# Front's queries and keys projected once for all 16 heads, and their rows spread over the partitions by 24 DMAs inside SBUF

## The chip, the core and the metric

The kernel runs on one core of one Trainium2 chip. The core has five engines that run side by side and meet only at semaphores: TensorE (PE) for matrix products, VectorE (DVE), ScalarE (ACT) and GpSimd (POOL) for elementwise work, and SyncE (SP), which here only issues DMAs. PE writes to PSUM, which GpSimd cannot read; the other data lie in SBUF, a memory of 128 partitions. The metric is the time of one execution on the device in microseconds (us).

## The reference, cut to what matters

Sixteen sequences of 512 tokens with 128 features pass four stages. The change is in the first of them, attention A with 16 heads of 8 dimensions.

```
x: (16, 512, 128)
x = x + attn_a(layernorm(x))     # this is what the change touches
x = x + ffn(layernorm(x))
x = x + attn_b(layernorm(x))     # 16 heads of 64, norms on q and k, two null keys, ALiBi, causal
x = x + ffn(layernorm(x))

def attn_a(x):
    qkv = (x @ Wqkv).reshape(b, s, 3, 16, 8)
    q, k, v = qkv[:, :, 0], qkv[:, :, 1], qkv[:, :, 2]
    att = einsum('bshd,bthd->bhst', q, k) / sqrt(8)
    # kept: the last 128 keys up to the query, and every 64th key before it
    att = softmax(where(sparse_mask, att, -inf))
    return einsum('bhst,bthd->bshd', att, v).reshape(b, s, 128) @ Wproj
```

## The kernel before, in words

**Five streams of steps.** For each sequence (0 to 15) there are five streams: F (front: attention A and the first feed-forward), P (projections, norms and splits for attention B), Z (peaks of attention B's scores, null keys, turns and output products, second feed-forward), S (scores of B and their exponentials) and V (weights times values, one step per head). Each stream is a list of numbered steps, and each engine has a function per stream that does its share of a step. The table `WEAVE` holds for each engine a string of letters that is repeated once per sequence; each letter takes the next step of its stream. `LAG` holds how many steps of each stream pass before its sequence 0 begins. The two tables together are the order of instructions on each engine; `woven` turns them into the list. In the steady state an engine works on F of sequence s, P of s - 1 and Z, S and V of s - 2 in one period.

**What F does at the start.** `xh_a` and `xl_a` are the high and low halves (both float16) of the normalised and transposed input, features on partitions. Products in which one operand would need more than float16 are made by `product` from three matmuls: high times high, low times high, high times low. For the scores of a group of four heads to be one matmul over the partitions, queries and keys are kept stacked: for group g, 96 partitions hold for each head its 8 dimensions three times (`REPS`), for keys as high, high, low, for queries as high, low, high. `ka4` and `qa4` are these stacks, four groups each. The weights are laid out the same way in `wa4h` and `wa4l`, at set-up, with every column three times, so a product makes 96 rows of which each dimension stands three times. F steps 6 to 13 do that eight times (keys groups 0 to 3, then queries): PE makes the product in `scores_a` or `out_a` (`PROJ_A`), ScalarE copies it as float16 into `ht`, and VectorE makes `ht * lo_rows + product` (L1537), which gives the high value where `lo_rows` is 0 and the low part where it is -1. Each of these ends counts up `a_stacked`.

**What waits for it.** GpSimd waits for `a_stacked` per group (F steps 8 to 11) and makes `km` (L853), the keys of each single head with the other heads' rows zero (`head_rows`): three key tiles in six instructions per group, then `kg` (L869) for the keys at every 64th place. PE's peak products (L943, L947, function `a_peaks`) need `km` of their group and the queries; VectorE takes their minimum into `amin`. They are followed by the scores (L979, L982), exponentials, weights times values and the output of attention A. The values come from F step 14, in `peaks_a`. The rows 96 to 127 of `qa4` take the negative peak per query (`lifted`), which `km` has constant rows for.

**DMAs.** SyncE loads `x_in` of the next sequence when attention A of the present one is added up (`a_added`), and stores the result `x_b` when the second feed-forward is done (`back_f_done`). VectorE's addition into `x_b` (L1687) waits until the store before has landed.

**Set-up.** Before the streams start, SyncE loads the first input and the weights with 31 DMAs, and VectorE prepares the constants, `wa4h` and `wa4l` among them (L757 to L769); a barrier ends it.

## Time and profile before

| | |
|---|---|
| median of 3 runs | 2691.6 us (2685.3 to 2691.6) |
| the profiled execution | 2687.8 us, span 2686.0 us |
| PE busy | 2507.0 us, 93% of the span |
| DVE busy | 1964.2 us, 73% |
| ACT busy | 1754.1 us, 65% |
| POOL busy | 1471.4 us, 55% |
| mean granted clock of PE | 0.971 of full speed |
| DMA engines busy | under a tenth of the time after the set-up |

The span is the time from the first to the last instruction of the profiled execution; the run's own time holds 1.8 us more. PE's matmuls are pipelined: the duration in a row is from issue to the end of the last result, and the next matmul starts before that. The distance from start to start is what a matmul costs a busy PE.

### The profile page before, as it was taken

What the parts mean: (1) busy time and instruction counts of PE and PEld (TensorE: products, weight loads), DVE (VectorE), ACT (ScalarE), POOL (GpSimd) and SP (SyncE); (2) the same over time, 40 slices, a digit from 0 to 9 for tenths busy, and PEclk for the clock granted to TensorE, in tenths of its full rate; (3) what the DMA queues carried; (4) which work ended last, traced back from release to release, by engine and by line L of the source; (5) the groups of instructions that cost most, each with busy time, mean ns of one, the idle gap of its engine ahead of it and who ended that gap; (6) DMA issues with size and microseconds to landing.
All of it is one profiled execution on the core that took longest, in us unless ns stands there. A gap on an engine that the chain in (4) does not pass through costs nothing.

```text
span 2686.0 us, 84556 instructions
## 1 busy us (share of the span) xinstructions
PE 2507.0 (93%) x34932; PEld 1626.1 (61%) x34932; DVE 1964.2 (73%) x4280; ACT 1754.1 (65%) x2775; POOL 1471.4 (55%) x2448
## 2 busy tenths in 40 slices
PE   2769999999999999999999999999999999999977
PEld 0335757657575765757566575756657575665746
DVE  6358595977869587695958769596886959688572
ACT  1246757667675766768577676867767686776755
POOL 3024737556473755647375663746566374656455
PEclk9779999999999999999999999999999999999988
DMA  1000000000000000000000000000000000000000
GB/s 43 1 5 2 7 5 6 6 2 6 6 7 5 7 6 2 6 6 7 5 6 2 6 6 6 7 5 7 2 6 6 6 7 5 6 2 6 2 5 6
DMA packets 20567, 16.42 MB, mean 6 GB/s; under 512 B 1856, under 2 KB 19936, under 8 KB 20064
## 3 DMA queue, kind: packets, MB, share of 16 engines
q1 hardware_dynamic: 20192, 11.02, 1.4%
q8 instruction: 284, 4.65, 0.7%
q14 instruction: 91, 0.75, 0.1%
HBM read 6.82 MB, written 4.19 MB: 4 GB/s over the span
## 4 chain that ended last, share of the span: by engine, by line
PE 70%; DVE 14%; POOL 10%; ACT 3%; issue 2%; DVEq 0%
PE scores_b L1192 11%; POOL km L853 8%; PE out_a L1001 5%; PE scores_a L979 4%; PE peaks_a L943 4%; PE scores_a L982 3%; PE peaks_b L1258 3%; PE scores_b L542 3%; PE peaks_a L947 3%; PE peaks_b L1153 3%; PE scores_b L544 2%; PE scores_b L543 2%; DVE scratch L1619 2%; PE out_b L1224 2%; DVE tops L1638 2%
## 5 line engine op out<-in xcount | busy, mean ns | idle before, releaser
L899 POOL TENSOR_TENSOR pl<-scratch,ph 128x256 f16<-128x256 f32 x1280 | 818.6, 671 | 286.6 <-ACT ph L537 285.9
L853 POOL TENSOR_TENSOR km<-front_space,head_rows 96x256 f16<-96x256 f16 x512 | 302.5, 622 | 503.8 <-PE scores_a L982 378.4
L887 POOL TENSOR_TENSOR kql<-scratch,kqh 128x256 f16<-128x256 f32 x512 | 333.0, 684 | 394.2 <-ACT kqh L537 394.2
L1416 ACT ACTIVATE scratch<-scores_b 128x1024 f32<-128x1024 f32 x320 | 326.7, 1021 | 118.4 <-PE scores_b L1202 99.5
L1638 DVE TENSOR_REDUCE tops<-peaks_b 128x2 f32<-128x1024 f32 (+2 forms) x384 | 320.9, 864 | 77.5 <-PE peaks_b L1162 74.2
L1339 ACT ACTIVATE front_space<-scores_a 128x512 f32<-128x512 f32 x448 | 265.2, 592 | 162.9 <-PE scores_a L982 161.5
L1483 DVE TENSOR_REDUCE amin<-peaks_a 128x2 f32<-128x512 f32 (+1 forms) x448 | 307.0, 685 | 63.5 <-PE peaks_a L947 62.1
L537 ACT ACTIVATE ph<-scratch 128x1024 f16<-128x1024 f32 x320 | 338.0, 1056 | 17.2 <-PE out_b L1226 13.8
L1224 PE MATMUL out_b<-vbh,ph 128*128 128x65 f16 x2560 | 285.7, 194 | 0.0
L1226 PE MATMUL out_b<-vbh,pl 128*128 128x65 f16 x2560 | 285.1, 194 | 0.0
L1225 PE MATMUL out_b<-vbl,ph 128*128 128x64 f16 x2560 | 284.7, 193 | 0.0
L1224 PEld LDWEIGHTS out_b<-vbh,ph 128*128 128x128 f16 x2560 | 243.1, 98 | 4.7
L1225 PEld LDWEIGHTS out_b<-vbl,ph 128*128 128x128 f16 x2560 | 240.3, 99 | 0.0
L1226 PEld LDWEIGHTS out_b<-vbh,pl 128*128 128x128 f16 x2560 | 237.7, 97 | 0.0
L1377 ACT ACTIVATE ph<-scores_b 128x512 f32<-128x512 f32 x256 | 152.9, 597 | 129.5 <-PE scores_b L544 120.8
L537 ACT ACTIVATE kqh<-scratch 128x512 f16<-128x512 f32 x256 | 158.8, 625 | 97.8 <-DVE scratch L1619 96.2
L943 PE MATMUL peaks_a<-mask_a,identb 128*128 128x512 bf16 x448 | 177.7, 397 | 24.9 <-POOL km L853 7.8
L1662 DVE RECIPROCAL rden_b<-out_b 128x4 f32<-128x4 f32 x256 | 45.6, 178 | 203.6 <-PE out_b L1226 202.5
L1600 DVE COPY scratch<-scores_b 128x512 f32<-128x512 f32 x256 | 171.5, 683 | 22.8 <-ACT ph L1377 21.7
L1217 PE MATMUL out_b<-nvx,pnx 96*128 96x65 f16 x1024 | 183.2, 197 | 1.2 <-DVE work_space L1665 1.1
L979 PE MATMUL scores_a<-mask_t,identb 128*128 128x512 bf16 x448 | 178.0, 397 | 5.1 <-ACT front_space L1339 4.0
L1001 PE MATMUL out_a<-front_space,va 128*9 128x128 f32 x3584 | 181.1, 281 | 1.1 <-ACT front_space L1339 1.1
(319 smaller groups left out, 6707.4 us busy)
## 6 DMA issues: line engine op xcount, KB each, us to landing
x_in<-in_L_attn_a_x SPq DMA_DIRECT2D x16, 256.0 KB, 2.9
out<-x_b SPq DMA_DIRECT2D x16, 256.0 KB, 2.3
kqh<-in_L_attn_b_Wkv SPq DMA_DIRECT2D x1, 1024.0 KB, 4.8
scratch<-in_L_attn_b_Wq SPq DMA_DIRECT2D x1, 512.0 KB
wout<-in_L_attn_b_Wout SPq DMA_DIRECT2D x1, 512.0 KB
scratch<-in_L_attn_a_Wqkv SPq DMA_DIRECT2D x1, 192.0 KB
nv_sb<-in_L_attn_b_null_kv SPq DMA_DIRECT2D x12, 4.0 KB
wproj<-in_L_attn_a_Wproj SPq DMA_DIRECT2D x1, 64.0 KB
```

What stands on the lines that cost most here:

```text
L537: return nc.scalar.activation(o, i, ACT.Copy, **kw)
L853: ins = nc.gpsimd.tensor_tensor(km[0:ROWS, kt % 3, g * GR + j:g * GR + j + 2, :], ka4[0:ROWS, g, kt * P:(kt + 1) * P].unsqueeze(1).broadca ...
L887: ins = nc.gpsimd.tensor_tensor(kql[:, a % 8 // 4, pair_of(a), s], raw[:, a % 8, s], kqh[:, a % 8 // 4, pair_of(a), s], ALU.subtract)
L899: ins = nc.gpsimd.tensor_tensor(pl[:, f % RING, s], pf[:, f % 3, s], ph[:, f % RING, s], ALU.subtract)
L1001: ins = pe.matmul(to(h), va[:, kt, h, :], prob_a[:, t % 3, r * P:(r + 1) * P], start=(g == 0 and c == 0), stop=True, skip_group_check=True)
L1192: pe.matmul(Z1[:, 512 * j + col:512 * j + col + w], left(r, h), right(r, h), start=first, stop=False, skip_group_check=True)
L1224: pe.matmul(o, hi, vh, start=False, stop=False, skip_group_check=True)
L1225: pe.matmul(o[:, 0:DB], hi, vl, start=False, stop=False, skip_group_check=True)
L1226: ins = pe.matmul(o, lo, vh, start=False, stop=True, skip_group_check=True)
L1416: act.activation(pf[:, f % 3, :], Z1[:], ACT.Exp).then_inc(b_exp, 1)
L1483: v.tensor_reduce(amin[:, i % 2, h0:h0 + nh, 0], SA[:].rearrange("p (h k) -> p h k", h=nh), AX.X, ALU.min).then_inc(a_peak, 1)
L1638: ins = v.tensor_reduce(tops[:, b // 4, i, 2 * b % HH:2 * b % HH + 2, NN], banks[:, :, col:col + (i + 1) * P], AX.X, ALU.max)
```

## The change

- `wa2h` and `wa2l` hold the weights of queries and keys once, 128 columns each, in place of the stacked `wa4h` and `wa4l`. Four operations on VectorE make them at set-up in place of 27; three small ones for `lo_rows` go too.
- F has two product steps (6: keys, 7: queries) in place of eight. Each makes all 16 heads' 128 rows. ScalarE copies them to `hl` as float16 (high), VectorE subtracts (low); `a_lo` counts these.
- SyncE gets new work in F steps 8 and 9: `stack` issues 12 DMAs for the keys when `a_lo` is at 1 and 12 for the queries when it is at 2. Each moves 32 partitions of 512 float16 (1 KB a partition, 32 KB) from `hl` to one third of one group of `ka4` or `qa4`.
- GpSimd waits for all 12 key DMAs before it masks the first group; PE's first peak product waits for all 12 query DMAs (`a_qstack`). The order of rows in a group changes with it, and `head_rows` follows.
- The peak products read 96 partitions of queries and keys and no longer 128.
- `WEAVE` and `LAG` are new for every engine.

```
     "PE": (
-        "FPFPFPFFZZZPFPFFFPPFPFFFFPFFFFZZFFFPFPFZFPPZFFFFFPFPFZFPPPFZFPPZFPFZFFZFFPPPPZFPFFFFPZFFPPFZFPZF"
...
+        "ZSSZVFFFFFSSZFFFFVFFFFFFFSSVZZVPPPPZZFVZZPPPVPZFFZPPZFZFPPPFPPFFFFPFFPPPFFZZZZZFFPFFFPPZZZFFPFFFF"
...
-    "PE": {"F": 96, "P": 85, "Z": 120, "S": 81, "V": 32},
+    "PE": {"F": 1, "P": 54, "Z": 83, "S": 47, "V": 22},
...
-        ht = half(front_space, 4 * S, 5 * S)
+        hl = half(front_space, 4 * S, 6 * S)
...
-                done(v.tensor_reduce(head_rows[:], parts, AX.X, ALU.add))
-                done(v.tensor_reduce(rep_rows[:], parts.rearrange("p h r -> p r h"), AX.X, ALU.add))
-                v.tensor_scalar(lo_rows[:, 0:1], rep_rows[:, 1:2], -1.0, None, ALU.mult)
-                done(v.tensor_scalar(lo_rows[:, 2:3], rep_rows[:, 2:3], -1.0, None, ALU.mult))
+                done(v.tensor_reduce(head_rows[:], part_rows[:].rearrange("p (r h) -> p h r", r=REPS), AX.X, ALU.add))
...
-                done(v.memset(wa4[:], 0.0))
                 for kind, sc in ((0, -WS), (1, WS)):
...
-                    for g in range(GR):
-                        for r in range(REPS):
-                            ins = v.tensor_scalar(stack[:, g, :, r, :], w[:, g, :, :], sc, None, ALU.mult)
+                    ins = v.tensor_scalar(wa2[:, kind, :], wa_sb[:, kind * D:(kind + 1) * D], sc, None, ALU.mult)
                 done(ins)
...
+                    def stack(dst, parts, stacked):
+
+                        for r, part in enumerate(parts):
+                            for g in range(GR):
+                                sp.dma_start(dst[r * 32:(r + 1) * 32, g, :], hl[g * 32:(g + 1) * 32, part, :]).then_inc(stacked, 16)
+
                     def front(n):
+                        if n == 8:
+                            sp.wait_ge(a_lo, at(a_lo, 1))
+                            stack(ka4, (0, 0, 1), a_stacked)
+                        if n == 9:
+                            sp.wait_ge(a_lo, at(a_lo, 2))
+                            stack(qa4, (2, 3, 2), a_qstack)
...
-                            pool.wait_ge(a_stacked, at(a_stacked, g + 1))
+                            pool.wait_ge(a_stacked, at(a_stacked, STACKS))
...
                             pe.wait_ge(va_ready, at(va_ready, 1))
+                            pe.wait_ge(a_qstack, at(a_qstack, STACKS))
...
-                                            qa4[:, h0 // GR, i * P:(i + 1) * P], km[:, kt % 3, h0:h0 + nh, :],
+                                            qa4[0:ROWS, h0 // GR, i * P:(i + 1) * P], km[0:ROWS, kt % 3, h0:h0 + nh, :],
...
-                        if 6 <= n < 14:
+                        if 6 <= n < 8:
                             a = n - 6
-                            kind, grp = 1 - a // 4, a % 4
                             pe.wait_ge(xl_ready, at(xl_ready, 1))
-                            if a > 1:
-                                pe.wait_ge(a_stacked, at(a_stacked, a - 1))
-                            product(PROJ_A[a % 2][:], wa4h[:, kind, grp, :], wa4l[:, kind, grp, :], xh_a[:], xl_a[:]
-                                    ).then_inc(a_proj, 1)
+                            product(PROJ_A[a][:], wa2h[:, 1 - a, :], wa2l[:, 1 - a, :], xh_a[:], xl_a[:]).then_inc(a_proj, 1)
...
-                            copy(ht[:, a % 2, :], PROJ_A[a % 2][:]).then_inc(a_hi, 1)
+                            copy(hl[:, 2 * a, :], PROJ_A[a][:]).then_inc(a_hi, 1)
...
-                            v.scalar_tensor_tensor(out=dst[:, grp, :], in0=ht[:, a % 2, :], scalar=lo_rows[:, 2 * kind:2 * kind + 1],
-                                                   in1=PROJ_A[a % 2][:], op0=ALU.mult, op1=ALU.add).then_inc(a_stacked, 1)
+                            v.tensor_tensor(hl[:, 2 * a + 1, :], PROJ_A[a][:], hl[:, 2 * a, :], ALU.subtract).then_inc(a_lo, 1)
```

The order on SyncE in the steady state. Before, one load and one store alternate:

```order
L835 DMA x_in<-in_L_attn_a_x 128x4x128 [waits a_added]
L841 DMA out<-x_b 128x4x128 [waits back_f_done]
L835 DMA x_in<-in_L_attn_a_x 128x4x128 [waits a_added]
L841 DMA out<-x_b 128x4x128 [waits back_f_done]
L835 DMA x_in<-in_L_attn_a_x 128x4x128 [waits a_added]
```

Now, with `front_space` the space that holds `hl`, `ka4` and `qa4`:

```order
L838 DMA x_in<-in_L_attn_a_x 128x4x128 [waits a_added]
L825 DMA front_space<-front_space 32x512 [waits a_lo]
L825 DMA front_space<-front_space 32x512 x11
L825 DMA front_space<-front_space 32x512 [waits a_lo]
L825 DMA front_space<-front_space 32x512 x11
L844 DMA out<-x_b 128x4x128 [waits back_f_done]
L838 DMA x_in<-in_L_attn_a_x 128x4x128 [waits a_added]
```

The 24 DMAs stand between a load and a store, and the store has moved behind them.

The order on VectorE from the first piece of the keys on, in the steady state; `rden_b` and `work_space` are the norm of a head of attention B (stream V), `proj_xn` and `proj_stats` belong to stream P. Before:

```order
L1537 SCALAR_TENSOR_TENSOR front_space<-front_space,lo_rows,scores_a 128x512 [waits a_hi]
L1662 RECIPROCAL rden_b<-out_b 128x4 [waits b_pv]
L1665 TENSOR_TENSOR work_space<-out_b,rden_b 128x4x64 [waits b_filled,vec_order]
L1537 SCALAR_TENSOR_TENSOR front_space<-front_space,lo_rows,out_a 128x512 [waits a_hi]
L1435 BN_STATS proj_stats<-proj_xn 128x6 [waits proj_ln_ready]
L1435 BN_STATS proj_stats<-proj_xn 128x6 x3
```

Now:

```order
L1533 TENSOR_TENSOR front_space<-scores_a,front_space 128x512 [waits a_hi]
L1657 RECIPROCAL rden_b<-out_b 128x4 [waits b_pv]
L1660 TENSOR_TENSOR work_space<-out_b,rden_b 128x4x64 [waits b_filled,vec_order]
L1443 TENSOR_SCALAR proj_xn<-x_f,proj_mv,proj_rstd 128x2x64 [waits proj_rstd_ready,proj_var_ready]
L1443 TENSOR_SCALAR proj_xn<-x_f,proj_mv,proj_rstd 128x2x64 x3
L1657 RECIPROCAL rden_b<-out_b 128x4 [waits b_pv]
L1660 TENSOR_TENSOR work_space<-out_b,rden_b 128x4x64 [waits b_filled,vec_order]
L1433 BN_STATS proj_stats<-proj_xn 128x6 [waits proj_ln_ready]
L1433 BN_STATS proj_stats<-proj_xn 128x6 x3
L1436 BN_AGGR proj_mv<-proj_stats 128x2 [waits vec_order]
L1436 BN_AGGR proj_mv<-proj_stats 128x2 x3
L1533 TENSOR_TENSOR front_space<-out_a,front_space 128x512 [waits a_hi]
```

Between the first subtraction (keys, `scores_a`) and the second (queries, `out_a`) VectorE now has two heads, four applications of a norm and a set of statistics.

The order on TensorE around the first two peak products; `scores_b<-xh_b,wbh` is a projection of stream P, `wout` an output product and `ident,work_space` a turn of stream Z. Before:

```order
L943 MATMUL peaks_a<-mask_a,identb 128x512 [waits a_keys,va_ready]
L947 MATMUL peaks_a<-km,front_space 128x512
L542 MATMUL scores_b<-xh_b,wbh 128x512 [waits b_xl]
L543 MATMUL scores_b<-xh_b,wbl 128x512
L544 MATMUL scores_b<-xl_b,wbh 128x512
L542 MATMUL scores_b<-xh_b,wbh 128x512 [waits xq_hi]
L543 MATMUL scores_b<-xh_b,wbl 128x512
L544 MATMUL scores_b<-xl_b,wbh 128x512
L943 MATMUL peaks_a<-mask_a,identb 128x512 [waits a_keys,a_peak]
```

Now:

```order
L947 MATMUL peaks_a<-mask_a,identb 128x512 [waits a_keys,a_qstack,va_ready]
L951 MATMUL peaks_a<-km,front_space 128x512
L1253 MATMUL peaks_b<-ident,work_space 128x128 [waits b_normed,b_obt]
L1253 MATMUL peaks_b<-ident,work_space 128x128 x3
L545 MATMUL scores_b<-xh_b,wbh 128x512 [waits b_raw]
L546 MATMUL scores_b<-xh_b,wbl 128x512
L547 MATMUL scores_b<-xl_b,wbh 128x512
L545 MATMUL scores_b<-xh_b,wbh 128x512 [waits b_raw]
L546 MATMUL scores_b<-xh_b,wbl 128x512
L547 MATMUL scores_b<-xl_b,wbh 128x512
L1258 MATMUL peaks_b<-wout,scratch 128x128 [waits b_obt]
L1258 MATMUL peaks_b<-wout,scratch 128x128 x3
```

The peak product also waits for the query DMAs now, a turn and an output product more stand between the first and the second one, and the first two projections stand ahead of both. On GpSimd the four masked groups follow one another without a split of stream S between the first and the second.

## Rows read from the trace of the kernel before

**Rows 1.** Windows of one period: stretch, length, busy of PE, PEld, DVE, ACT, POOL.

```profile
946.00:955.82 9.82, 9.82 (x160) 7.90 (x156) 8.71 (x28) 8.41 (x16) 6.83 (x12) 1.00 0.01 3
...
995.10:1004.92 9.82, 9.25 (x87) 5.17 (x86) 9.30 (x16) 7.04 (x14) 7.22 (x11) 1.00 0.02 6
...
sum 157.12, PE 153.77 PEld 100.27 DVE 119.16 ACT 107.81 POOL 90.09; mean PE 9.61 PEld 6.27 DVE 7.45 ACT 6.74 POOL 5.63
```

**Rows 2.** Timeline of PE, sequence 6: start, length, line, operands, idle before.

```profile
951.63 0.39 PE L542 MATMUL scores_a<-front_xn,wa4h 128*128 128x512 f16 x1
951.85 0.38 PE L543 MATMUL scores_a<-front_xn,wa4l 128*128 128x512 f16 x1
...
965.65 0.39 PE L943 MATMUL peaks_a<-mask_a,identb 128*128 128x512 bf16 x1
...
971.49 0.38 PE L943 MATMUL peaks_a<-mask_a,identb 128*128 128x512 bf16 x1 [0.46 <-POOL km L853]
```

**Rows 3.** Groups of instructions by line: count, busy us, mean ns, idle before.

```profile
L1537 DVE SCALAR_TENSOR_TENSOR front_space<-front_space,lo_rows,out_a 128x512 f16<-128x512 f16 x64 | 47.4, 741 | 1.1 <-ACT front_space L537 1.1
...
L537 ACT ACTIVATE front_space<-scores_a 128x512 f16<-128x512 f32 x64 | 38.2, 597 | 44.0 <-PE scores_a L544 43.9
```

**Rows 4.** Timeline of PE: a head, a score fill, an output product, a turn, `head_sum`.

```profile
924.44 0.20 PE L1217 MATMUL out_b<-nvx,pnx 96*128 96x65 f16 x1
...
925.48 0.63 PE L1058 MATMUL peaks_a<-ident,ot 128*128 128x128 f32 x4
...
950.53 0.34 PE L1192 MATMUL scores_b<-aug_q,aug_k 64*128 64x384 f16 x2
...
953.96 1.14 PE L1258 MATMUL peaks_b<-wout,scratch 128*128 128x128 f32 x8
954.94 0.60 PE L1253 MATMUL peaks_b<-ident,work_space 128*128 128x128 f32 x4
955.38 0.38 PE L542 MATMUL scores_a<-front_xn,wa4h 128*128 128x512 f16 x1
...
1015.47 1.07 PE L1092 MATMUL out_b<-ph,head_sum 128*32 128x512 f32 x8
```

**Rows 5.** Timeline of SyncE's queue: issue of DMAs, from set-up to the last load.

```profile
3.20 0.92 SPq L561 DMA_DIRECT2D scratch<-in_L_ffn_W_r  x1
...
13.61 2.14 SPq L561 DMA_DIRECT2D nv_sb<-in_L_attn_b_null_kv  x6
...
148.28 152.49 SPq L835 DMA_DIRECT2D x_in<-in_L_attn_a_x  x2
...
457.90 0.37 SPq L835 DMA_DIRECT2D x_in<-in_L_attn_a_x  x1
...
2347.66 0.37 SPq L835 DMA_DIRECT2D x_in<-in_L_attn_a_x  x1
```

**Rows 6.** Timeline of PE at set-up: its first instruction, which waits for the loads.

```profile
17.16 0.88 PE L637 MATMUL peaks_a<-ident,scratch 128*128 128x128 f32 x3 [17.16 <-DMA nv_sb<-in_L_attn_b_null_kv]
```

**Rows 7.** DMA issues by line: count, KB each, median us from issue to landing.

```profile
out<-x_b SPq DMA_DIRECT2D x16, 256.0 KB, 2.3
```

**Rows 8.** Timeline of DVE at set-up: first and last of the 27 weight operations.

```profile
29.54 0.91 DVE L757 MEMSET scratch<- 128x1024 f32 x1 [0.16 <-issue]
...
33.39 1.23 DVE L769 TENSOR_TENSOR wa4l<-scratch,wa4h 128x1024 f16<-128x1024 f32 x1
```

**Rows 9.** Timelines of PE and POOL in sequences 0 and 1.

```profile
49.26 0.61 PE L542 MATMUL scores_a<-front_xn,wa4h 128*128 128x512 f16 x1 [1.42 <-DVE front_xn L1526]
...
66.09 0.58 PE L943 MATMUL peaks_a<-mask_a,identb 128*128 128x512 bf16 x1 [1.42 <-POOL km L853]
...
52.22 13.72 POOL L853 TENSOR_TENSOR km<-front_space,head_rows 96x256 f16<-96x256 f16 x24 [40.87 <-DVE front_space L1537]
...
172.33 14.18 POOL L853 TENSOR_TENSOR km<-front_space,head_rows 96x256 f16<-96x256 f16 x24 [73.03 <-DVE front_space L1537]
```

More of the change, by code:

```diff
@@ L62 @@
+        "PPPPPPPPPPPPPPPP"),
     "POOL": (
[L63 to L66 removed]
+        "FPPPPPPPPPPPPPPPPPPPPPPPPPPPPPFFFFFFFFFFFFFFFFFFFFFFFFFFFFFFFFFFFFFFFFPPPPPPPPPPPPPPPPPPFFFFFFPP"
@@ L71 @@
-        "ZZZFPPPFFZZZPFFF"),
+        "ZSSZVFFFFFSSZFFFFVFFFFFFFSSVZZVPPPPZZFVZZPPPVPZFFZPPZFZFPPPFPPFFFPFFPPPFFZZZZZFFPFFFPPZZZFFPFFFF"
+        "FPFPFFPFFPFFPFFPFZZZPPFFFFFPFFPZZPPFZFFPFFFZFPPFFZPPFPFFFFZPPFPFZFZFFPPPFFZPFFZFPFFPFZFFFFPPZFZF"
+        "PPFFZZFSSFZZFFFZSSFFFZSSFZSSFZFSSZFVFFZSSFZFVFFZSSFFFZSSFZSSFVFSSZFFFSSVFFSSFZZSSFVFSSFZZVSSZVFF"
+        "FFSSVFFFVSSFFFVZ"),
     "ACT": (
-        "PFPFFFZZPPFFPPFFFFPFFFFFFFFFPPPPPFFFFFFPFFFFFPPPPFPPFFFPPFFPPFFFFFFPPPFFFPPFFFZZZZZZZZZZZZZZZZPZ"
@@ L81 @@
+        "FFZZZFFFFFFZZZFFFFZZVZZZZZVFFFFFFVZZVFFFFFFFFFFFFFFFVZZFFFVFFVFFFVFFVFFFSSSSSSSSSSSSSSSSSSSSSSSS"
         "SSSSSSSSSSSSSSSS"),
@@ L242, in program @@
         epsb = sb("epsb", [P, 4])
-        wa4h = sb("wa4h", [P, 2, GR, P], F16)
-        wa4l = sb("wa4l", [P, 2, GR, P], F16)
+        wa2h = sb("wa2h", [P, 2, D], F16)
+        wa2l = sb("wa2l", [P, 2, D], F16)
         wavh = sb("wavh", [P, D], F16)
@@ L330, in program @@
         a_hi = sem("a_hi")
+        a_lo = sem("a_lo")
+        a_qstack = sem("a_qstack")
         a_stacked = sem("a_stacked")
@@ L755, in _ @@
                 v.tensor_scalar(nks[:, 1:2], nks[:, 0:1], 1e-24, None, ALU.max).then_inc(null_ss, 1)
-                done(v.memset(wa4[:], 0.0))
                 for kind, sc in ((0, -WS), (1, WS)):
-                    w = wa_sb[:, kind * D:(kind + 1) * D].rearrange("p (g h d) -> p g h d", g=GR, d=DA)
-                    stack = wa4[:, kind, :, 0:ROWS].rearrange("p g (h r d) -> p g h r d", h=GR, r=REPS)
-                    for g in range(GR):
-                        for r in range(REPS):
-                            ins = v.tensor_scalar(stack[:, g, :, r, :], w[:, g, :, :], sc, None, ALU.mult)
-                done(ins)
-                wv = wa4[:].rearrange("p k g c -> p (k g c)")
-                whv = wa4h[:].rearrange("p k g c -> p (k g c)")
-                wlv = wa4l[:].rearrange("p k g c -> p (k g c)")
-                done(v.tensor_copy(whv, wv))
-                done(v.tensor_tensor(wlv, wv, whv, ALU.subtract))
+                    ins = v.tensor_scalar(wa2[:, kind, :], wa_sb[:, kind * D:(kind + 1) * D], sc, None, ALU.mult)
+                done(ins)
+                done(v.tensor_copy(wa2h[:], wa2))
+                done(v.tensor_tensor(wa2l[:], wa2, wa2h[:], ALU.subtract))
                 done(v.tensor_scalar(colx[:, 0:1], cols[:, 2:3], 8.0, None, ALU.mult))
@@ L959, in a_glob @@
                         for g in range(GR):
-                            ins = pe.matmul(SA[:, 0:n], qa4[:, g, i * P:(i + 1) * P], keys_at(g, n),
+                            ins = pe.matmul(SA[:, 0:n], qa4[0:ROWS, g, i * P:(i + 1) * P], keys_at(g, n)[0:ROWS, :],
                                             start=(g == 0), stop=(g == GR - 1))
```

41 lines of the change are left out of this document (16 added, 25 removed), and 6 rows, old and new, of the table LAG.

## The prediction

> **What bounds the kernel now.** I read the windows over one period first. The kernel works on 16 sequences, and each engine runs a fixed interleaving of the front of one sequence, the projections of the one before and the scores of the one before that. The period is the distance of two input loads: (2347.66 - 457.90) / 12 = 157.5 us [rows 5]. In such a period TensorE is busy for 153.8 of 157.1 us, VectorE 119, ScalarE 108, GpSimd 90 [rows 1]; a reader should see that only 3.35 us of TensorE idle time are left, so that whatever leaves TensorE's stream shortens the period unless a new wait takes its place. Then the timeline: around the projection products TensorE runs matmul after matmul, 0.22 us from start to start at 512 columns, and one of its few waits is 0.46 us for GpSimd's masked keys `km` [rows 2]. Later in the period VectorE is as close to its limit (9.30 of 9.82 us [rows 1]), so its load counts too.
>
> Everything below is summed against the profiled execution's own 2687.8 us; the median of the three runs shown is 2691.6, so I add 2 us at the end. Fill and drain: loads for sequences 1 and 2 come at 148.3 and 300.8, the last at 2347.7 [rows 5], so 14 sequences (2 to 15) pass their front in the full period and two (0 and 1) in the fill.
>
> **Removed.** Per sequence the products go from 8 to 2 groups of three matmuls: 18 x 0.217 us = 3.9 us of TensorE [rows 2]. ScalarE loses 6 copies of 0.60, VectorE 6 passes of 0.74 and 2 get a little cheaper: 3.6 and about 4.5 us [rows 3]. VectorE's relief matters: it falls in the same stretch (8.7 of 9.8 us busy [rows 1]) and so keeps VectorE level with a TensorE that is 3.9 us earlier. Over 14 sequences: at most 54.6 us.
>
> **Added: a chain with a transfer in it.** Call T the start of the first product (keys). Before, the first stacked quarter left VectorE soon after it, GpSimd started masking, and the first peak product stood at T + 14.0 (965.65 - 951.63 [rows 2]). Now nothing may be masked until all 12 key DMAs have landed, and no peak product may start until the 12 query DMAs have too.
> TensorE's slots, counted from the order of the new kernel with the pieces of [rows 2, 4]: two products 1.3, five heads at 1.04, value products 0.9 (15 narrow ones), one score fill 1.1, then four output products at 0.98, three turns of `peaks_b` and two of `scores_b` at 0.44, and two projections at 0.65. The first peak product comes at T + 16.0. By the same pieces the second is at 19.1, the third at 20.5, the fourth (behind `head_sum`, 1.0) at 23.2.
> Keys: products 0.65 + 0.2, copy 0.60, subtraction 0.7 (a little under the 0.74 of [rows 3]), hand-overs: SyncE starts at T + 2.3. No row shows a DMA inside SBUF. Small loads of the setup are issued six in 2.14 us, so 0.36 each, and the dearest near one took 0.92 alone [rows 5]; 128-row loads lie between, near 0.5. The DMAs are small and of one kind, so I take 0.36 to 0.5. Landing: the last small load's issue ended at 15.75, and TensorE was released at 17.16 [rows 5, 6], so 1.4; a 256 KB store takes 2.3 [rows 7]. Keys are there at T + 8.0 to 10.6. GpSimd then masks four groups at 6 x 0.59 = 3.5 us each (14.18 for 24 [rows 9]): 11.5 to 14.1, 15 to 17.7, 18.5 to 21.2, 22 to 24.7, against slots at 16.0, 19.1, 20.5, 23.2. Queries: VectorE has two heads and a set of statistics ahead of the second subtraction, and the second of these heads follows the score fill on TensorE, so SyncE can start them at T + 7.9 or when free; they land at 13.6 to 16.7, against 16.0. New stall: 0 to 1.5 us, in place of the old 0.46. I take +0.2 a sequence net, from -0.5 to +1.1. The matmuls on 96 rather than 128 rows I price at nothing, as spacing goes by columns in these rows, with 0.2 for safety in the range.
> By the Trainium skill's page "DMA: Bandwidth & Descriptors", section "Anatomy of one DMA", every DMA carries a fixed cost of about 2.0 us, most of it the write receipt, and its "Bandwidth" section calls transfers under 64 KB dominated by descriptors; these are 32 KB. Paid one behind another, that would be an estimated 50 us per sequence; the setup rows, with six loads issued in 2.14 us and all there 1.4 us after the last, show receipts that overlap.
>
> SyncE's queue: the store of one sequence's result now stands behind the query DMAs, at T + 12 to 14, landed by T + 17; VectorE's addition that needs it comes after the last output product, T + 20.4. No cost, 3 us of cover. The next input load stands behind the store, with far more cover.
>
> **Fill.** In sequence 0 nothing covers the chain. Before, products start at 49.26 and the fourth peak product, released by GpSimd, at 66.09, 16.8 us on; masks began 3.0 us after the products [rows 9]. Now they begin 8.5 to 11.2 us after (0.5 for the first products, 0.61 long there against 0.39 [rows 2, 9]), so the fourth peak slips by 5.5 to 8.2 us; take 7. Sequence 1 has the same chain (masks at 172.33, 14.2 us without a break [rows 9]) with only projections beside it; 3 to 8, take 5.5. The setup gets shorter: zeroing, 24 scalings, copy and subtraction filled 29.54 to 34.62 on VectorE, which is on the setup's path to the end [rows 8]; four short operations stay, at a quarter of the width, about 1 us: -4. Fill in total: +8.5 (from +4.5 to +12.5).
>
> **Sum.** 2687.8 - 14 x (3.9 - 0.2) + 8.5 = 2644.5, and 2 for the median: 2646.5. Ends: 2687.8 - 14 x 4.4 + 4.5 = 2631 and 2687.8 - 14 x 2.6 + 12.5 = 2664.
>
> **Rivals.**
> Better than that: the new order also moves heads, turns and projections against each other. If it takes away half of the 3.35 us idle time a period [rows 1], 14 x 1.7 = 23 us more: 2622. For it: the waits are small and depend on neighbours. Against: most of them are for VectorE where it is nearly full.
> VectorE paces: in the stretch where it is busy for 9.3 of 9.8 us [rows 1] it gives back nothing, the 3.9 us turn into TensorE idle time there, and the fill stays: 2687.8 + 8.5 = 2696. Against: VectorE loses 4.5 us as well.
> Slower, by slow issue on SyncE: if each stack DMA holds SyncE for 0.92 us, as one setup load did [rows 5], the queries land at T + 2.3 + 22.1 + 1.4 = 25.8, a stall of 9.8 us in place of 0.46: 14 x 5.4 = 76, and about 24 in the fill: 2788. It decides from the point where the stall eats the 3.9 us, that is 0.7 us per issue ((20.4 - 3.7) / 24). Against: six loads in 2.14 us.
> Slower by far: each DMA waits for the one ahead, 24 x 2.3 = 55 us [rows 7], some 41 us of stall, 37 net in 14 periods, and 80 in the fill: about 3290. The skill's fixed cost, taken serially, would do this. The overlap in the setup speaks against it.
>
> **Numbers.** Forecast 0.67, better 0.16, VectorE 0.07, slow issue 0.08, serial 0.02. The range 2618 to 2674 takes in the forecast with its ends and the better case, and leaves out the rest. A measurement of this kernel can tell about 0.3% (8 us) from no change. Faster: 0.67 + 0.16 + 0.02 of the VectorE case = 0.85; same 0.05; slower 0.10.
>
> **What would show it.** Right: in the windows of one period of the changed kernel some 153.8 us length, TensorE busy about 150; 288 fewer projection matmuls; first peak product 14 to 17 us after the product, waiting for `km` or for a DMA by less than 1 us; 12 issues in 4.3 to 6 us; masks of sequences 0 and 1 starting 8 to 11 us after the products. Wrong: `peaks_a` with a wait of several us on a DMA in each period, VectorE's addition to `x_b` waiting for the store, a period above 155 us, or new waits elsewhere, which the moved order could bring at places that I did not cost.

## The result, and the profile of the changed kernel

| | kernel before | changed kernel |
|---|---|---|
| median, us | 2689.57 | 2750.39 |
| range of the runs, us | 2685.29 to 2691.62 | 2746.49 to 2756.04 |
| profiled execution, us | 2687.8 | 2746.5 |
| period between input loads, us | 157.5 | 161.0 |
| TensorE busy and idle in the period of sequence 6, us | 153.8 and 3.35 | 150.4 and 9.97 |

The ratio of the times is 1.023, with a 95% interval of 1.0203 to 1.0256: slower, where 2646.5 us was forecast. The rival of slow issue on SyncE is the one that came about, in its mechanism.

The windows of one period of the changed kernel, as in [rows 1] (stretch, length, busy of PE, PEld, DVE, ACT, POOL, the granted clock, DMA share, GB/s):

```profile
981.32:991.34 10.02, 9.69 (x154) 8.59 (x152) 6.29 (x22) 5.22 (x10) 7.76 (x13) 1.00 0.19 49
991.34:1001.36 10.02, 6.61 (x32) 4.30 (x32) 3.82 (x7) 1.79 (x3) 9.69 (x20) 0.83 0.16 43
1001.36:1011.38 10.02, 8.90 (x57) 3.53 (x57) 8.64 (x26) 5.11 (x11) 0.00 (x0) 1.00 0.01 2
...
1051.46:1061.48 10.02, 8.59 (x97) 4.60 (x93) 9.86 (x15) 4.62 (x9) 2.59 (x5) 1.00 0.00 1
...
sum 160.32, PE 150.35 PEld 98.51 DVE 116.35 ACT 105.55 POOL 91.15; mean PE 9.40 PEld 6.16 DVE 7.27 ACT 6.60 POOL 5.70
```

TensorE is busy 3.4 us less than before, near the 3.9 us of the removed matmuls, but it is idle 6.6 us more. One stretch stands out: from 991 on TensorE, VectorE and ScalarE all go quiet together while GpSimd is full, and TensorE's granted clock falls to 0.83 of full. The stretch from 1051 on, in which VectorE is full (9.86 of 10.02 us) and TensorE waits for it, is not the change's doing. The kernel before has the same one, at the same place of its period, and TensorE is idle as long in it, 1.45 us against 1.43:

```profile
1024.56:1034.38 9.82, 8.37 (x101) 4.37 (x98) 9.79 (x16) 5.31 (x10) 2.98 (x5) 1.00 0.01 2
```

What they wait for stands in SyncE's queue and in TensorE's timeline of sequence 6, answering to [rows 2, 5]. Its first projection product starts at T = 974.63.

```profile
976.83 16.54 SPq L825 DMA_DIRECT2D front_space<-front_space  x24
993.41 0.58 SPq L844 DMA_DIRECT2D out<-x_b  x1
```

```profile
974.63 0.38 PE L545 MATMUL scores_a<-front_xn,wa2h 128*128 128x512 f16 x1
...
994.75 0.38 PE L947 MATMUL peaks_a<-mask_a,identb 128*128 128x512 bf16 x1 [3.74 <-issue]
994.96 0.42 PE L951 MATMUL peaks_a<-km,front_space 96*128 96x512 f16 x1
...
996.03 0.63 PE L545 MATMUL scores_b<-xh_b,wbh 128*128 128x512 f16 x1
996.45 0.63 PE L546 MATMUL scores_b<-xh_b,wbl 128*128 128x512 f16 x1
```

SyncE begins at T + 2.2 and needs 16.54 us for the 24 issues, 0.69 each. The last query DMA is issued near T + 18.3, lands 1.9 us later, and the first peak product starts at T + 20.1. TensorE had run out of other work at T + 16.4 and stood for 3.74 us. The row puts this wait down to "issue", which stands where the profile shows no releaser; in eight of the sequences it names the DMA. Soon behind the pause matmuls of 512 columns start 0.42 us apart instead of 0.22: the granted clock is half of full, 1.2 GHz, from 995.2 to 998.6.

Over the whole run this is in the groups of waits of TensorE (engine, tile, line, releaser: us in total, times, longest), where nothing like it stood before:

```profile
PE peaks_a L947 <- DMA front_space<-front_space: 46.7, 8, 14.7
PE peaks_a L947 <- issue: 25.9, 7, 4.2
```

Without the 14.7 us of sequence 0 that is 58 us over 14 sequences, 4.1 us each.

The durations of the 384 issues (line, count, min/median/max in ns, first and last start), and their landing (count, KB, us):

```profile
L825 SPq DMA_DIRECT2D front_space<-front_space x384: 507/591/1832, 47.9 to 2440.2; - x192
```

```profile
front_space<-front_space SPq DMA_DIRECT2D x384, 32.0 KB, 1.9
```

The profiled execution adds up: the period grew by 3.5 us, times 14 is 49, and the second load after the first was issued at 309.57 instead of 300.40 (the prediction's 300.8 is where that issue ends), 9 us more of fill; 58 of the 58.7 us.

### The profile page after: what moved, and what is told of

It reads as the page before. It is cut to its first block, busy times and chain, and to the rows that moved or that the text cites. A ratio compares the mean times of both kernels' runs of the same rounds, so it can differ in the third digit from the quotient of the medians.

```text
span 2744.7 us, 83954 instructions
## 1 busy us (share of the span) xinstructions
PE 2455.0 (89%) x34644; PEld 1593.6 (58%) x34644; DVE 1895.0 (69%) x4158; ACT 1705.2 (62%) x2679; POOL 1469.8 (54%) x2448
## 4 chain that ended last, share of the span: by engine, by line
PE 75%; DVE 12%; SPq 4%; ACT 3%; issue 3%; POOL 1%; DMA 1%; DVEq 0%; ACTq 0%
PE scores_b L1192 11%; PE out_a L1005 5%; SPq L825 4%; PE peaks_a L947 4%; PE peaks_b L1258 4%; PE peaks_b L1153 3%; PE scores_a L983 3%; PE scores_b L545 3%; DVE amin L1481 3%; PE peaks_a L951 3%; PE scores_a L986 3%; PE scores_b L547 3%; PE scores_b L546 3%; PE out_b L1224 2%; PE out_b L1226 2%
## 5 line engine op out<-in xcount | busy, mean ns | idle before, releaser
L986 PEld LDWEIGHTS scores_a<-front_space,km 128*128 128x128 f16 x1792 | 139.7, 99 | 66.3 <-issue 3.3
```

## Experiments

In what follows "late queries" is my theory after the result: 24 issues at some 0.66 us each bring the queries 4 us behind TensorE's slot. The rivals are the new order of the instructions by itself, VectorE's pace, and the traffic of the DMAs.

**The same 24 DMAs, group by group.** Each group of four heads gets semaphores of its own:

```diff
-    for r, part in enumerate(parts):
-        for g in range(GR):
-            sp.dma_start(dst[r*32:(r+1)*32, g, :], hl[g*32:(g+1)*32, part, :]).then_inc(stacked, 16)
+    for g in range(GR):
+        for r, part in enumerate(parts):
+            sp.dma_start(dst[r*32:(r+1)*32, g, :], hl[g*32:(g+1)*32, part, :]).then_inc(stacked[g], 16)
...
-    pool.wait_ge(a_stacked, at(a_stacked, STACKS))
+    pool.wait_ge(a_stacked[g], at(a_stacked[g], STACKS))
...
-    pe.wait_ge(a_qstack, at(a_qstack, STACKS))      # once, ahead of all peaks
+    pe.wait_ge(a_qstack[g], at(a_qstack[g], STACKS))  # ahead of group g's first peak
```

> The changed kernel with the same 24 DMAs in another order and with a semaphore for each group of four heads: SyncE issues the three key DMAs of group 0, then of group 1, and so on, then the queries in the same way; GpSimd masks a group as soon as its three key DMAs are in, and a first peak waits only for the three query DMAs of its own group. Theory (late queries): at the 0.66 us per DMA that the changed kernel showed, group 0's queries are in at T+2.2 + 15 x 0.66 + 1.9 = T+14.0 instead of T+20, ahead of the slot at T+16.3, and the later groups at T+16.0, 18.0 and 20.0 ahead of slots at 19.1, 20.5 and 23.2. The pause of 3.7 us goes, with it the stretch at 1.2 GHz behind it; period near 154, time 2645 to 2665. Rival (the new order of the instructions costs by itself): it is the same here, so 2735 to 2755. Rival (the traffic of 24 DMAs disturbs the other engines): as many and as large, so 2735 to 2755.

Measured: 2669.64 us, ratio 0.9928 to the kernel before (0.9912 to 0.9944): 81 us less than the changed kernel, and now faster than before, though a little above the theory's range. The issues take as long as they did (16.87 us in this period), and the order of the instructions is the same, so neither the traffic nor the order explains the loss; the arrival does. First peak at T + 16.2, with no wait. But two lines show what was behind it:

```profile
944.35 16.87 SPq L826 DMA_DIRECT2D front_space<-front_space  x24
961.26 0.58 SPq L845 DMA_DIRECT2D out<-x_b  x1
```

```profile
963.85 0.69 DVE L1684 TENSOR_TENSOR x_b<-peaks_b,x_f 128x512 f32<-128x512 f32 x1 [1.09 <-DMA out<-x_b]
```

The store behind the stacks now holds up VectorE's addition by 1.09 us. In the changed kernel that addition had come after the pause and waited 0.20 us for TensorE alone.

**Fewer and more issues.** 21 DMAs (one takes the third copy of all groups, with the rows of group 0 for each of them) and 28 (the first copy also goes into the 32 partitions that the first peaks do not read):

```diff
-    stack(qa4, (2, 3, 2), a_qstack)
+    stack(qa4, (2, 3), a_qstack)                          # 21: eight, and one more
+    sp.dma_start(qa4[64:96, :, :], hl[0:32, 2, :].unsqueeze(1).broadcast_to([32, GR, S])).then_inc(a_qstack, 16)
...
+    stack(qa4, (2, 3, 2, 2), a_qstack)                    # 28
```

> The changed kernel with 9 DMAs for the queries instead of 12: the third copy of all four groups goes by one DMA, which takes group 0's rows for every group (so the values of groups 1 to 3 are wrong in that copy); the bytes are the same. Theory (the count of issues on SyncE sets when the queries are there): 3 x 0.66 = 2.0 us sooner a sequence, the pause of 3.7 us falls to about 1.7, 2750 - 14 x 2.0 = 2722, within 2705 to 2735. Rival (bytes or landing set it): 2745 to 2755. Rival (the new order costs by itself): 2745 to 2755.

> The changed kernel with 16 DMAs for the queries instead of 12: the first copy is also put into the 32 partitions that the first peaks do not read, and the first peak waits for all 16. Theory (late queries): 4 x 0.66 = 2.6 us later a sequence, 2750 + 14 x 2.6 = 2787, within 2775 to 2800. Rival (VectorE's pace or the new order sets the period, and the pause is only where it shows): 2750 to 2760.

Measured: 2724.90 us, ratio 1.0138 (1.0114 to 1.0162), and 2795.93 us, ratio 1.0398 (1.0382 to 1.0413). Against the changed kernel's 1.023, three issues fewer give 25 us, 1.8 a sequence (3 x 0.69 = 2.1), and four more cost 46 us, 3.3 a sequence (4 x 0.69 = 2.8). The waits of TensorE on the DMAs with 28:

```profile
PE peaks_a L947 <- DMA front_space<-front_space: 101.3, 13, 17.3
```

The 21 move as many bytes as the 24, so the count of issues is what tells, not the bytes. Three fewer and four more both change the time at once, so the arrival of the queries is what ends last.

**The old order with the new code.** The tables and lags of TensorE, ScalarE, VectorE and GpSimd are those of the kernel before.

> The changed code with the order tables and lags of the kernel before on TensorE, ScalarE, VectorE and GpSimd, and the changed kernel's own for SyncE. The 18 matmuls are gone here too, so TensorE asks for the first peak at T + 14.0 - 3.9 = T+10, while the queries come near T+20. Theory (late queries): a pause near 10 us in each sequence, 2688 - 52 + 14 x 10 = 2776, within 2750 to 2800. Rival (the new order of the instructions is what costs, not the DMAs): below 2700.

Measured: 2892.16 us, ratio 1.0751 (1.0733 to 1.0769). The rival falls, and the theory had the direction but not the place. In this order the long wait of sequence 6 is not at the first peak:

```profile
1041.43 3.47 POOL L856 TENSOR_TENSOR km<-front_space,head_rows 96x256 f16<-96x256 f16 x6 [9.54 <-DMA front_space<-front_space]
1044.85 2.55 POOL L902 TENSOR_TENSOR pl<-scratch,ph 128x256 f16<-128x256 f32 x4
```

```profile
1047.45 0.23 PE L1217 MATMUL out_b<-nvx,pnx 96*128 96x65 f16 x1 [10.94 <-POOL pl L902]
```

GpSimd stands 9.54 us at its first mask for all twelve key DMAs, and behind the mask in its queue stand the low halves `pl` of the second attention. TensorE waits 10.94 us for those. In the order of the changed kernel GpSimd has that work ahead of its masks. So where all twelve DMAs are awaited at once, the change needs the new order. The old order with a wait for each group was not run.

**The store ahead of the stacks.** SyncE's step of the store moves ahead of the 24 DMAs, everything else as in the run by group:

```diff
-    "SP": "F" "Z"*58 "F"*135 ...      LAG Z 232
+    "SP": "F"*135 "Z"*58 ... "F"      LAG Z 174
```

> The kernel of the run by group with one more move: SyncE's step that stores a finished sequence stands ahead of the 24 stacking DMAs instead of behind them. In the run by group the store was issued at 961.26, behind 16.87 us of stacking DMAs, though the rows in x_b had been final since 837.11 + 0.89, and VectorE's next addition into x_b waited 1.09 us for it at 963.85; TensorE waits for VectorE in the 30 us behind that. Theory (the addition's wait is now on the path, since the pause before it is gone): about 1 us a sequence, 2670 - 13 x 1 = 2657, within 2648 to 2664. Rival (VectorE makes the wait up elsewhere): 2665 to 2673.

Measured: 2659.48 us, ratio 0.9892 (0.9878 to 0.9907), 10 us less than by group, 0.7 a sequence. The rival, that VectorE makes it up elsewhere, falls. This is the fastest of all the kernels here, 1.1% faster than before and inside the range that was forecast for the change, though it is not the kernel that was forecast. Its loads are 155.4 us apart, and the windows of one period sum to:

```profile
sum 155.40, PE 149.66 PEld 98.47 DVE 117.31 ACT 105.34 POOL 91.42; mean PE 7.48 PEld 4.92 DVE 5.87 ACT 5.27 POOL 4.57
```

In it TensorE is busy 4.1 us less than in [rows 1], and idle 5.7 instead of 3.35. The granted clock is 1.00 all through the stretch of the first peaks.

**Eight DMAs, through HBM.** Can the issues go down by more?

```diff
+    sp.dma_start(hbm[a].rearrange("k p s -> p k s"), hl[:, 2*a:2*a+2, :]).then_inc(a_out, 16)
+    sp.wait_ge(a_out, 16 * at(a_out, a + 1))
+    for r, part in enumerate(parts):
+        sp.dma_start(dst[r*32:(r+1)*32, :, :], hbm[a, part].rearrange("(g p) s -> p g s", g=GR)).then_inc(stacked, 16)
```

> The store stands first as in the run before it. The 24 DMAs are replaced by 8: for the keys, and again for the queries, one DMA writes both halves of all 128 rows to a buffer in HBM, SyncE waits for it, and three DMAs read the rows back, 32 partitions by four groups each. Theory (the count of issues sets the arrival, each hop lands in about 2 us): keys written from T+2.3 to T+5, read back by T+9; queries written when VectorE's second subtraction is done, T+8, read back by T+15, ahead of the slot at T+16.3; about the time of the run with the store first, 2648 to 2668. Rival (the first masks now wait for all four groups, T+9 instead of T+6, and a hop through HBM lands later than inside SBUF): keys past T+11 and queries past T+17, 2680 to 2720.

Measured: 2662.50 us, ratio 0.9905 (0.9890 to 0.9920), no different from the run before it. SyncE's queue, and issue and landing by kind:

```profile
945.83 0.36 SPq L828 DMA_DIRECT2D hbm<-front_space  x1
947.97 1.97 SPq L831 DMA_DIRECT2D front_space<-hbm  x3
951.73 0.38 SPq L828 DMA_DIRECT2D hbm<-front_space  x1
953.89 1.25 SPq L831 DMA_DIRECT2D front_space<-hbm  x3
```

```profile
front_space<-hbm SPq DMA_DIRECT2D x96, 128.0 KB, 2.5
hbm<-front_space SPq DMA_DIRECT2D x32, 256.0 KB, 2.2
```

SyncE issues for 4.0 us in place of 16, and everything has landed by T + 14 (T is 943.6 here), ahead of the slot at T + 16.3. Two quite different ways of being on time give the same time. So once the rows are on time the transfers cost nothing that these runs can tell, and what is left of the idle time has another cause.

**The queries' upper halves from ScalarE's queue.**

```diff
     copy(hl[:, 2*a, :], PROJ_A[a][:]).then_inc(a_hi, 1)
+    if a == 1:                                            # on ScalarE
+        act.wait_ge(a_hi, at(a_hi, 2))
+        for g in range(GR):
+            for r in (0, 2):
+                act.dma_start(qa4[r*32:(r+1)*32, g, :], hl[g*32:(g+1)*32, 2, :]).then_inc(a_qstack[g], 16)
```

> The kernel with the store first, but the eight DMAs with the upper halves of the queries are issued by ScalarE, right behind its copy of them; SyncE issues the keys' twelve and then the four with the lower halves. Group 0's queries are then in at T+2.2 + 13 x 0.66 + 1.9 = T+12.7, group 3's at T+14.7 instead of T+20. Theory (arrival is already early enough by group, and the issues cost ScalarE its own time): ScalarE gives 8 x 0.6 = 4.8 us at T+3 to T+8, where TensorE waits for its copies; slower than the run with the store first by 1 to 4.8 us a sequence, 2670 to 2725. Rival (the queries' arrival still costs 0.7 us a sequence, and ScalarE has room, being 64% busy): 2640 to 2655.

Measured: 2748.84 us, ratio 1.0219 (1.0202 to 1.0236): 89 us slower than with the store first, 6.4 us a sequence, more than the theory's 4.8.

```profile
973.61 6.27 ACTq L1324 DMA_DIRECT2D front_space<-front_space  x8
979.98 1.06 ACT L541 ACTIVATE ph<-scratch 128x1024 f16<-128x1024 f32 x1 [6.40 <-issue]
```

```profile
PE peaks_b L1261 <- ACT scratch L541: 60.6, 15, 4.7
```

The eight issues hold ScalarE for 6.27 us, 0.78 each, and TensorE then waits for ScalarE's copies. SyncE is not slowed by the second queue: over sequences 2 to 15 its first twelve issues took 8.7 us on average, and 8.8 in the kernel with the store first, where it issues alone. The Trainium skill, "DMA: Bandwidth & Descriptors", section "Issuing engines are not separate DMA queues", says that a second issuing engine only saves the sequencer's time for the issues, which it calls usually small beside the DMA. Here that time is not small: one issue costs about 0.6 us or more against 1.9 us to its landing, the costs of a row of issues add up, and ScalarE does nothing else meanwhile.

**What an issue costs, by itself.** Behind the last store of the changed kernel, six series of twelve DMAs on SyncE with nothing beside them:

```diff
+    forms = [(32 partitions by 1 KB), (8 by 1 KB), (128 by 1 KB), (32 by 64 bytes),   # inside SBUF
+             (32 rows by 1 KB from HBM), (1 partition by 1 KB inside SBUF)]
+    for f, form in enumerate(forms):
+        for k in range(12): sp.dma_start(*form(k)).then_inc(x_tried, 16)
+        sp.wait_ge(x_tried, 16 * 12 * (f + 1))
```

> The changed kernel, and behind its last store six series of 12 DMAs on SyncE, a wait for all 12 between two series: (1) 32 partitions by 1 KB inside SBUF, as in the change; (2) 8 partitions by 1 KB; (3) 128 partitions by 1 KB; (4) 32 partitions by 64 bytes; (5) 32 rows by 1 KB from HBM; (6) one partition. Nothing else runs beside them. Theory (an issue costs what the stacking showed, by its form): series 1 at 0.6 us each, series 5 at the 0.36 of the kernel's loads. Rival (any issue behind another costs 0.6, whatever it moves): all six near 0.6. Rival (partitions or bytes set it): series 2, 4 and 6 near 0.4, series 3 over 1 us. The time is the changed kernel's and some 6 x 9 us more.

Measured, in the order of the series (min/median/max ns of an issue, first and last start):

```profile
L860 SPq DMA_DIRECT2D front_space<-x_b x12: 513/591/593, 2747.4 to 2754.3; - x12
```

```profile
L860 SPq DMA_DIRECT2D front_space<-x_b x12: 624/625/688, 2756.1 to 2763.9; - x12
```

```profile
L860 SPq DMA_DIRECT2D front_space<-x_b x12: 528/601/603, 2765.7 to 2772.7; - x12
```

```profile
L860 SPq DMA_DIRECT2D front_space<-in_L_attn_a_x x12: 370/421/423, 2783.8 to 2788.8; - x12
L860 SPq DMA_DIRECT2D front_space<-x_b x12: 583/589/590, 2790.7 to 2797.6; - x12
```

(The fourth, of 64 bytes, had a median of 597. The whole took 2802.52 us, in one execution.) Inside SBUF an issue costs 0.59 to 0.63 us whether it moves 1 partition or 128, 1 KB or 128 KB; from HBM the same 32 KB cost 0.42. Start to start it is (2754.3 - 2747.4) / 11 = 0.63 in the first series against 0.45 from HBM. The rival of bytes and partitions falls, and so does the one that any issue behind another costs the same. 24 x 0.63 is 15.1, which is what the 24 of sequence 0 took (15.15 us). Sequence 6 showed 16.5; the other 1.4 us come in beside other work.

**VectorE's load.** What holds the remaining idle time? In the stretch of the first attention VectorE is nearly full, so its 16 copies of raw products were given to ScalarE, in the kernel with the store first and in the kernel before:

```diff
-    v.tensor_copy(raw[:, a % 8, :], R[...]).then_inc(b_raw, 1)            # VectorE
+    copy(raw[:, a % 8, :], R[...]).then_inc(b_raw, 1)                     # ScalarE, behind its square
```

> The kernel of the run with the store first, and VectorE's 16 copies of the second attention's raw products (scores_b into scratch, 0.67 us each) are done by ScalarE, each right behind its square of the same bank. In the run with the store first, TensorE was busy 149.7 of a period of 155.4 us, and 4.4 of the 5.7 idle us fell between 956 and 1019, where VectorE was busy 6.4 to 7.6 of every 7.77 us and ScalarE 3.0 to 5.2. Theory (what is left of the gain is held back by VectorE's load in that stretch): VectorE loses 16 x 0.67 = 10.7 us there, the idle falls by 1.5 to 4 us a period, 2659 - 14 x (1.5 to 4) = 2603 to 2640. Rival (TensorE waits for the turns of peak and maximum, whatever VectorE's load): 2650 to 2665. Rival (ScalarE's queue now waits where VectorE's did, and holds up the copies that TensorE needs): above 2665.

> The kernel before with the same move of the 16 copies from VectorE to ScalarE, and nothing else. Theory (VectorE's load holds back only the changed order, where TensorE has less to do): the kernel before has 3.35 us of idle TensorE in a period of 157.1, so 0 to 2 us a period, 2660 to 2690. Rival (the copies on VectorE cost both kernels the same): the same difference as between the run with the copies moved and the one with the store first.

Measured: 2681.82 us, ratio 0.9980 (0.9970 to 0.9989), and 2710.51 us, ratio 1.0085 (1.0068 to 1.0101). Both lose 22 to 23 us, so it is the second expectation's rival and the first one's last rival that held. VectorE has 9 us less to do in a period, and yet the period is 157 us:

```profile
sum 157.00, PE 150.62 PEld 98.58 DVE 108.23 ACT 112.83 POOL 91.62; mean PE 7.53 PEld 4.93 DVE 5.41 ACT 5.64 POOL 4.58
```

Summed over the run, TensorE's waits for VectorE fell only from 146 to 140 us, and those for ScalarE grew from 37 to 47; in the kernel before they went from 116 to 111 and from 23 to 47. So the move does not pay in either kernel, and a VectorE with less to do is hardly felt by TensorE. That speaks against the theory that VectorE's load holds back the gain. It does not exclude it, since ScalarE was loaded in exchange.

**The shorter front alone, without DMAs.** In the kernel before, one matmul in place of three per projection product:

```diff
-    product(PROJ_A[a % 2][:], wa4h[:, kind, grp, :], wa4l[:, kind, grp, :], xh_a[:], xl_a[:]).then_inc(a_proj, 1)
+    pe.matmul(PROJ_A[a % 2][:], wa4h[:, kind, grp, :], xh_a[:], start=True, stop=True).then_inc(a_proj, 1)
```

> The kernel before with its order, and one product (high by high) instead of three in each of the eight projections of queries and keys; the other two are left out, so the result is less exact. 16 matmuls less a sequence, 16 x 0.217 = 3.5 us of TensorE, and no DMA, no other order. Theory (a shorter front on TensorE meets VectorE's pace, so that only about half of it shortens a period): 1.5 to 2.5 us a period, 2688 - 14 x (1.5 to 2.5) = 2653 to 2667. Rival (what TensorE saves, the period saves, as the prediction took it): 2688 - 14 x 3.5 = 2639, within 2633 to 2645. Rival (the eight projections go at the pace of ScalarE's copy and VectorE's stacking, not of TensorE): 2680 to 2690.

Measured: 2685.69 us, ratio 0.9994 (0.9985 to 1.0003): 16 matmuls fewer in each sequence, 3.5 us from start to start, and nothing gained. The rival that the projections go at the pace of their copies held. Where the time went, in TensorE's waits:

```profile
PE out_a L1019 <- DVE front_space L1536: 15.6, 28, 0.8
...
PE peaks_a L943 <- POOL km L853: 13.4, 15, 1.6
...
PE scores_a L1019 <- DVE front_space L1536: 5.4, 6, 1.1
```

The products wait for VectorE's stacking of the one two before, and the first peaks for GpSimd's masks (7.8 us of that in the kernel before). In the old chain of quarters a saved matmul is only waited out.

**The turns that are left.** In the kernel with the store first these waits of TensorE are larger than in the kernel before:

```profile
PE peaks_a L1053 <- DVE oa L1512: 12.8, 18, 0.7
PE peaks_a L1053 <- DVE amin L1483: 12.5, 16, 0.8
PE peaks_a L949 <- DVE x_a L1554: 12.4, 14, 0.9
```

They are the turns of the second and the first lift and the addition into `x_a`; the lifts' waits come to 25 us here, and to 2.8 in the kernel before. Three single moves in TensorE's order try to cover them: the first lift behind the square sums, the second behind the last value product, and one head-fan matmul ahead of the peak that waits for `x_a`.

> The kernel of the run with the store first, with three single moves in TensorE's order. The four transposes of the first lift (L1053, 0.78 us of waiting for VectorE's maximum at 966.73) go behind the eight matmuls of the square sums (L1094), the transposes of the second lift (0.72 us at 983.18) behind three matmuls of the value projection, and one head-fan matmul (L1116) goes ahead of the peak that waited 0.89 us for VectorE's addition into x_a at 991.59. Theory (what is left of the gain is lost in the turns between TensorE and VectorE where the changed order gives them no other work, not in the DMAs and not in VectorE's load): 0.78 + 0.72 + 0.22 = 1.7 us a period, 2659 - 14 x 1.7 = 2635, within 2630 to 2645. Rival (the waits come back at the next turn, since VectorE's own chain sets the pace there): 2652 to 2660.

Measured: 2684.97 us, ratio 0.9981 (0.9972 to 0.9990), 25 us slower than with the store first and outside both ranges. The waits came back larger:

```profile
PE scores_b L1116 <- DVE scratch L1616: 25.2, 19, 2.2
PE peaks_a L949 <- ACT front_space L541: 22.5, 33, 0.7
```

Two more runs follow, the lift moves alone, and the lifts with work on both sides, for which another head-fan matmul is put forward behind the second lift:

> The run with the store first, with the two lift moves of the run before this one (the transposes behind the square sums, and behind the value projection) and without its third, the head-fan matmul. In that run the head-fan matmul waited 1.55 us at 1003.42 where the peak had waited 0.89, and behind each lift turn the next peak waited 0.68 for ScalarE's copy. Theory (the third move lost the time, the two lift moves only trade a wait ahead of the turn for one behind it): 2655 to 2665, as with the store first. Rival (the lift moves lose by themselves): 2675 to 2690.

> As the run beside it, and behind the first lift's transposes stand six matmuls of the value projection (1.3 us, ahead of the next peak and of the first score), behind the second lift's one head-fan matmul. Theory (both sides of the turn are then covered, 0.78 and most of 0.72 us a period come off): 2659 - 14 x 1.3 = 2641, within 2635 to 2652. Rival (the peaks and scores, now 1.3 us later, hold up VectorE's and ScalarE's chain, which has no slack there): 2660 to 2690.

Measured: 2667.99 us, ratio 0.9931 (0.9917 to 0.9946), and 2683.82 us, ratio 0.9982 (0.9972 to 0.9991). The lift moves alone lose 8.5 us, a little past the theory's range: the wait ahead of the turn goes, and 22.5 us of waiting for ScalarE's copy come behind it. The other 17 of the 25 us come with the one head-fan matmul that was put forward. With work on both sides the turns are covered and it is slower still, within the rival's range. TensorE now waits at other places, among them:

```profile
PE peaks_a L949 <- DVE amin L1483: 15.1, 38, 1.2
...
PE scores_b L1116 <- DVE vbl L1610: 13.2, 16, 0.9
```

The second of these is the line of the head-fan matmuls, where this wait came to 1.0 us with the lift moves alone. How much of the 16 us between the two runs comes from that matmul and how much from the cover is not separated. I read it so that each turn is a link in a chain of peak, maximum, lift, copy and next peak over one bank, and later work of that chain gives back what the cover saved. That the remaining 1.6 us a period to the forecast 153.8 lie in these turns is what the waits say; no run here got them back, so it stays argued, not shown.

## Why the prediction was wrong, step by step

**The step that failed** is the issue time: "The DMAs are small and of one kind, so I take 0.36 to 0.5." It is 0.59 by itself, 0.63 from start to start, 0.69 in sequence 6. The rows taken for it were loads from HBM, which by themselves cost 0.42; DMAs inside SBUF are dearer, and the series show that size is not the reason. At 0.69 the prediction's own chain gives T + 2.3 + 16.5 + 1.4 = T + 20.2 for the queries, and T + 20.1 was measured. The "dearest near" row, 0.92, was the bound that held the truth; it was put into a rival at 0.08.

**Where that rival's threshold stood was wrong too.** It was to decide from 0.70 us per issue, by making the stall equal to the 3.9 us that are saved. At 0.69 the kernel already lost 2.3%. In the period of sequence 6 TensorE's idle time grew by 6.6 us: 3.74 in the pause and 2.9 at other waits, of which 2.4 are also there with the store first, where no query comes late. The threshold left out these waits, and the 9 us of fill.

The granted clock has a share as well, and not only behind the pause: the kernel before also falls to half of full, at other places (0.83 in 1034.38 to 1044.20). Averaged over twelve periods, what the granted clock fell short of full came to 1.7 us a period before, 2.3 in the changed kernel and 0.8 with the store first.

If an issue had cost the 0.5 us that I took as the upper end, the same chain would give T + 2.3 + 12 + 1.4 = T + 15.7, in time for the slot. That is an estimate; the runs that were on time, by group or through HBM, took 2659 to 2670 us.

**The landing** was right. The prediction counted 1.4 us from the end of the last issue; that end was at 976.83 + 16.54 = 993.37 and the peak product started at 994.75. The 1.9 us in the rows count from the start of an issue. The Trainium skill's fixed cost of about 2.0 us ("DMA: Bandwidth & Descriptors", "Anatomy of one DMA") is near these 1.9 us, though that section states it for DMAs that GpSimd issues and the prediction took it for every DMA. It was not paid one behind another, as 24 were issued in 16.5 us. The serial rival fell as the prediction argued.

**"Whatever leaves TensorE's stream shortens the period"** was half right. TensorE's busy time fell by 3.4 us, and by 4.1 with the store first, against 3.9 in the sum. But the period fell by only 2.1 in the best kernel, and in the old order, with 3.5 us fewer matmuls and the stacking still there, not at all. Among these runs only the removal, the new order and early arrival together gave a gain.

**The waits at new places** ("which the moved order could bring at places that I did not cost") are there: 2.4 us of additional idle time a period in the kernel with the store first.

**The fill** came out near in its sum: +8.5 forecast, 309.57 - 300.40 = 9.2 measured at the second load. Its pieces were off, in part against each other. The products of sequence 0 start at 45.07 instead of 49.26 (-4.2, forecast -4); the fourth peak follows 25.6 us on instead of 16.8, a slip of 8.8 where 8.2 was the upper end. Masks begin 11.8 us after the products where 11.2 was the upper end. By the next load sequence 0 is only 2.9 us late.

```profile
45.07 0.61 PE L545 MATMUL scores_a<-front_xn,wa2h 128*128 128x512 f16 x1 [1.41 <-DVE front_xn L1524]
...
64.46 0.58 PE L947 MATMUL peaks_a<-mask_a,identb 128*128 128x512 bf16 x1 [14.65 <-DMA front_space<-front_space]
...
70.70 0.59 PE L947 MATMUL peaks_a<-mask_a,identb 128*128 128x512 bf16 x1 [1.59 <-POOL km L856]
```

**The store** cost nothing, as said, but for another reason: it was issued at T + 18.8, not T + 12 to 14, and only the pause kept VectorE's addition behind it. With the pause gone it cost 0.7 us a sequence, which moving it gave back.

**SyncE's start** at T + 2.2 was forecast at 2.3, and the slot of the first peak, T + 16.0, was T + 16.4 when TensorE ran out of work.

## What to carry to other kernels

A row of small HBM loads is no price for DMAs inside SBUF; a chain of many small DMAs is paced by its issues, so count them, multiply by a measured issue of the same kind, and let the consumer wait for the part that it needs first. Whatever stands behind them in an in-order queue, a store on SyncE, a subtraction on GpSimd, a copy on ScalarE, waits as well. And when a wait of this kind goes, look for the next one at once: here grouping gave 81 us, moving the store 10 more, and eight DMAs for 24 then gave nothing.

## What the runs showed of the hardware that I had not expected

- What an issue on SyncE costs followed from where the data lies and not from its size: inside SBUF 0.59 to 0.63 us for 1, 8, 32 or 128 partitions and for 64 bytes or 1 KB each; from HBM 0.42; a write to HBM of 256 KB 0.36 to 0.38.
- What stands just ahead of it counts too. The store of 256 KB takes 0.38 us to issue in the kernel before, 0.58 right behind the stacks, and 0.51 right behind the input load. There, with the store first, it lands after 3.4 us (median); it was 2.3 in the kernel before [rows 7].
- A second issuing engine did not slow SyncE: its first twelve issues of a sequence took 8.7 us on average with ScalarE issuing beside it, and 8.8 without.
- Some issues take much longer than the rest. In sequences 0 and 1 of the changed kernel none of the 24 is over 0.61 us, while in each later one two or three are over 0.7, in sequence 6 one of 1.04 and one of 1.38 us; over the run the longest is 1.83 against a median of 0.59. What delays them is not shown.
- Behind a pause of 3.74 us TensorE's matmuls ran at 1.2 GHz for 3.4 us; without the pause the granted clock stayed at 1.00 there, and fell elsewhere in the period.
